# Interleaving VectorE's choice of the expert with the normalisation of its input, and an earlier start for the first expert product

### What does this kernel compute?

```python
def moe(x, gate_w, gate_b, W1, b1, W2, b2):
    logits = x @ gate_w.T + gate_b
    top = jnp.argmax(logits, axis=-1)
    onehot = jax.nn.one_hot(top, N_EXPERTS, dtype=x.dtype)
    h = jax.nn.relu(jnp.einsum('btd,ehd->bteh', x, W1) + b1)
    y = jnp.einsum('bteh,edh->bted', h, W2) + b2
    return jnp.einsum('bted,bte->btd', y, onehot)
...
x = x + moe(rmsnorm(x, norm2_w), gate_w, gate_b, W1, b1, W2, b2)
```

### What was edited?

VectorE's operations for one pass stay the same ones, in another order. Before: maximum, equal, rank, second maximum, equal for the three copies, cast (this signals `onehot_ready`), then `n2T`, `n2T_high`, `n2T_low`. After: maximum, equal, `n2T`, rank, `n2T_high`, second maximum, equal for the copies, cast (`onehot_ready`), `n2T_low`. `begun` issues an operation and gives back the count to wait for later. The mask signals its high part by itself, and the first product of a chunk waits for that alone; the second waits for both parts.

```diff
+        mask_high = signal("mask_high", NE)
...
                     pe.matmul(bank[:, 0:cols], high, x_high, start=True, stop=False)
+                    if c % NC == 0:
+                        pe.wait_ge(*mask_ready.at(item, c // NC + 1))
                     pe.matmul(bank[:, 0:cols], high, x_low, start=False, stop=False)
...
-                pe.wait_ge(*mask_ready.at(item, c // NC + 1))
+                pe.wait_ge(*mask_high.at(item, c // NC + 1))
...
+            def begun(ins):
+
+                ins.then_inc(dve_step.sem, 1)
+                return dve_step.at(0, next(steps))
...
-                for last in (False, True):
-                    then(V_.tensor_reduce(top[:, 0:tiles], scored, AX.X, ALU.max))
-                    copies = NPART if last else 1
-                    ins = V_.tensor_tensor(onehot[:, 0:tiles, 0:copies, :], scored.unsqueeze(2).to_broadcast([P, tiles, copies, NE]),
-                                           top[:, 0:tiles].unsqueeze(2).unsqueeze(3).to_broadcast([P, tiles, copies, NE]), ALU.is_equal)
-                    if last:
-                        V_.tensor_copy(choice[:, NOWN:NOWN + tiles], top[:, 0:tiles]).then_inc(onehot_ready.sem, 1)
-                    else:
-                        then(ins)
-                        then(V_.tensor_tensor(scored, onehot[:, 0:tiles, 0, :], rank[:, 0:tiles, :], ALU.mult))
+                then(V_.tensor_reduce(top[:, 0:tiles], scored, AX.X, ALU.max))
+
+            def at_top(item, copies):
+
+                scored = logit[:, 0:TILES, :]
+                return V_.tensor_tensor(onehot[:, 0:TILES, 0:copies, :], scored.unsqueeze(2).to_broadcast([P, TILES, copies, NE]),
+                                        top[:, 0:TILES].unsqueeze(2).unsqueeze(3).to_broadcast([P, TILES, copies, NE]), ALU.is_equal)
 
             def norm2(item):
 
-                i, cols = bank_of(item, "FROW"), OWN
+                i, cols, scored = bank_of(item, "FROW"), OWN, logit[:, 0:TILES, :]
+                equal = begun(at_top(item, 1))
                 dve.wait_ge(*filled(item, "FROW"))
                 dve.wait_ge(*read_out(item, "T_X2"))
                 V_.tensor_tensor(n2T[:, 0:cols], x2T[:, 0:cols], W[i][:, 0:cols], ALU.mult).then_inc(w_free[i].sem, 1)
-
-            def split_input(item):
-
-                cols = OWN
+                dve.wait_ge(*equal)
+                ranked = begun(V_.tensor_tensor(scored, onehot[:, 0:TILES, 0, :], rank[:, 0:TILES, :], ALU.mult))
                 dve.wait_ge(*read_out(item, "FROW"))
-                then(V_.tensor_scalar(n2T_high[:, 0:cols].bitcast(I32), n2T[:, 0:cols].bitcast(I32), high_bits[:, 0:1], None, ALU.bitwise_and))
+                high = begun(V_.tensor_scalar(n2T_high[:, 0:cols].bitcast(I32), n2T[:, 0:cols].bitcast(I32), high_bits[:, 0:1], None, ALU.bitwise_and))
+                dve.wait_ge(*ranked)
+                highest = begun(V_.tensor_reduce(top[:, 0:TILES], scored, AX.X, ALU.max))
+                dve.wait_ge(*highest)
+                at_top(item, NPART)
+                V_.tensor_copy(choice[:, NOWN:NOWN + TILES], top[:, 0:TILES]).then_inc(onehot_ready.sem, 1)
+                dve.wait_ge(*high)
                 V_.tensor_tensor(n2T_low[:, 0:cols], n2T[:, 0:cols], n2T_high[:, 0:cols], ALU.subtract).then_inc(n2T_split.sem, 1)
...
-                for dst, part in ((xe, n2T_high), (xe_low, n2T_low)):
-                    ins = V_.scalar_tensor_tensor(out=dst[:, e % 2, 0:cols].bitcast(F32R), in0=chosen[:, 0:cols], scalar=float(NE - e), in1=part[:, 0:cols],
-                                                  op0=ALU.is_equal, op1=ALU.mult)
-                ins.then_inc(mask_ready.sem, 1)
+                for dst, part, made in ((xe, n2T_high, mask_high), (xe_low, n2T_low, mask_ready)):
+                    V_.scalar_tensor_tensor(out=dst[:, e % 2, 0:cols].bitcast(F32R), in0=chosen[:, 0:cols], scalar=float(NE - e), in1=part[:, 0:cols],
+                                            op0=ALU.is_equal, op1=ALU.mult).then_inc(made.sem, 1)
```

More of the change, by code:

```diff
@@ L1688, in run @@
                     split(item, "qk".index(what[-1]))
-                elif what == "split_x":
-                    split_input(item)
                 elif what == "moments":
```

### What did one profiled run look like?

The page is one execution under the profiler, slowest core; times in us unless marked ns, Lnnn a source line. Parts: engine busy times, 40 slices in busy tenths (PEclk is TensorE's granted clock), DMA queues, the critical chain, the costliest instruction groups (busy, mean ns, idle before and its releaser), DMA issues.

```text
span 212.1 us, 3848 instructions; the slowest of 8 cores (208.0 to 212.1 us)
## 1 busy us (share of the span) xinstructions
PE 177.9 (84%) x1360; PEld 117.4 (55%) x1372; DVE 121.0 (57%) x471; ACT 92.0 (43%) x173; POOL 49.5 (23%) x123
## 2 busy tenths in 40 slices
PE   2799899579888888888999997789898879677994
PEld 1544466223343445568989965645444545445994
DVE  4459499898859454352383146365779694345110
ACT  3250734300414789746455626213344636512452
POOL 7690002500203315500201031014000536420000
PEclk9999999956799999999999999979999999999799
DMA  2579200000000000000000000000000000000000
GB/s 60 122 140 297 64 3 2 0 0 3 2 0 0 3 0 5 0 0 3 0 5 0 0 3 0 0 0 0 3 0 2 2 3 0 3 0 0 0 3 25
DMA packets 3770, 3.97 MB, mean 19 GB/s; under 512 B 1572, under 2 KB 3240, under 8 KB 3496
## 3 DMA queue, kind: packets, MB, share of 16 engines
q1 hardware_dynamic: 3752, 3.74, 7.3%
HBM read 3.60 MB, written 0.13 MB: 18 GB/s over the span
## 4 chain that ended last, share of the span: by engine, by line
PE 43%; DVE 29%; issue 12%; ACT 11%; DMA 2%; POOL 1%; SPq 0%; DVEq 0%; ACTq 0%; POOLq 0%
DVE score L1475 11%; PE score L1260 8%; ACT pT L808 6%; PE work L1200 6%; PE work L1065 4%; PE score L1223 2%; PE work L961 2%; PE score L1242 2%; PE score L1200 2%; PE work L943 2%; DVE row_max L1475 2%; DMA wdkv<-in_WdkvT 2%; PE work L945 2%; PE work L944 2%; PE work L929 1%
## 5 line engine op out<-in xcount | busy, mean ns | idle before, releaser
L808 ACT ACTIVATE pT<-score 128x768 f32<-128x768 f32 (+2 forms) x40 | 30.1, 814 | 31.2 <-PE score L1242 31.1
L1475 DVE CUSTOM_DVE_ANT_0 score<-score,mask_q 128x128 f32<-128x128 f32 (+3 forms) x64 | 29.2, 524 | 4.6 <-PE score L1223 4.6
L1260 PE MATMUL score<-w,hid 128*128 128x128 f32 x192 | 31.3, 288 | 0.3 <-ACT hid L901 0.2
L1260 PEld LDWEIGHTS score<-w,hid 128*128 128x128 f32 x192 | 26.0, 196 | 1.3 <-ACT hid L901 1.1
L901 ACT ACTIVATE hid<-work,b 128x256 f32<-128x256 f32 x38 | 18.0, 475 | 18.5 <-PE work L945 18.4
L1200 PE MATMUL work<-mask_q,ident_b 128*128 128x512 bf16 x77 | 24.0, 454 | 0.5 <-issue 0.4
L1223 PE MATMUL score<-ks,qs 32*128 32x256 f32 (+3 forms) x96 | 17.1, 440 | 6.6 <-DVE row_max L1475 4.1
L676 POOL TENSOR_SCALAR_AFFINE_SELECT pT<-pT 128x256 f32<-128x256 f32 x32 | 12.3, 418 | 36.7 <-ACT pT L808 36.7
L1475 DVE CUSTOM_DVE_ANT_0 score<-score,own_mask 128x512 f32<-128x512 f32 (+1 forms) x32 | 16.9, 590 | 4.4 <-PE score L1223 4.3
L1065 PE MATMUL work<-pT,v 128*32 128x256 f32 (+3 forms) x320 | 17.1, 336 | 1.2 <-DVE pT L1502 1.0
L696 POOL TENSOR_TENSOR pT<-pT,own_keep 128x128 int32<-128x128 int32 (+1 forms) x21 | 11.0, 553 | 26.1 <-ACT pT L808 26.1
(11 more groups left out here) (252 smaller groups left out, 301.8 us busy)
## 6 DMA issues: line engine op xcount, KB each, us to landing
hid<-in_W1T SPq DMA_DIRECT2D x1, 1024.0 KB
w<-in_W2T SPq DMA_DIRECT2D x1, 1024.0 KB, 10.9
x_rows<-in_x SPq DMA_DIRECT2D x1, 256.0 KB, 3.0
cos<-in_cos SPq DMA_DIRECT2D x1, 256.0 KB, 4.3
turned_sin<-in_sin SPq DMA_DIRECT2D x2, 128.0 KB, 4.3
own_cos<-in_own_cos SPq DMA_DIRECT2D x1, 128.0 KB, 10.5
own_turned_sin<-in_own_sin SPq DMA_DIRECT2D x2, 64.0 KB, 9.9
pick_own<-in_pick_own SPq DMA_DIRECT2D x1, 128.0 KB, 9.1
```

Of the source, the lines that this page charges most:

```text
L808: nc.scalar.activation(dst, src, ACT.Exp, scale=SCALE).then_inc(sc_free[i].sem, 1)
L1260: last = pe.matmul(accum_y[:, t * P:(t + 1) * P], hid[:, c % 4, t * P:(t + 1) * P], w2[:, c, :], start=False, stop=(c == NCH - 1 and t == ...
L1475: ins = V_.tensor_tensor_reduce(SC[i][:, j, to:to + cols], SC[i][:, j, to:to + cols], masks[:, T - cols:T], 1.0, LOWEST, ALU.add, ALU.max, ...
```

### What were the times without the change?

| what | value |
|---|---|
| median of the runs | 214.09 us |
| time of the profiled execution | 213.88 us |
| span of its slowest core | 212.1 us |
| TensorE busy | 177.9 us (84%) |
| VectorE busy | 121.0 us (57%) |
| ScalarE busy | 92.0 us (43%) |
| chain that ended last, by engine | PE 43%, DVE 29%, issue 12%, ACT 11% |
| `n2T` product (L1572), one | 0.41 to 0.42 us |
| `n2T_high` (L1578), one | 0.35 us |
| `n2T_low` (L1579), one | 0.43 us |
| mask of one part (L1591), one | 0.42 us |
| small operations of the choice, one | 0.16 to 0.18 us |

### What was expected?

TensorE takes its work in fixed order, so whatever idles it carries on. Last pass -0.14, second +0.3 and first +0.15 sum to about +0.3 us: 214.4 us, range 213.6 to 215.1.

### Faster or slower?

Run time stayed within half a per cent, up by 0.46%.

The changed kernel took 215.03 us (median of 15 executions, 214.56 to 215.77) against 214.24 us for the kernel before on the same chips. The ratio is 1.0046, 95% interval 1.003 to 1.0061: slower by 0.46%, or 0.98 us. The two medians differ by 0.79 us.

The account below looks back on a forecast made before the run.

Parts of the forecast that it names:

- Last pass: -0.14 forecast: Last pass: choice arrives 0.42 us later and holds the first mask (192.90, not 192.84); second product at 193.80, not 193.94.
- Second pass: +0.3 forecast: Second pass: VectorE waits for the spread factor, cast ends at 107.52, not 106.45; TensorE stands still about 0.3 us.
- First pass: +0.15 forecast: First pass: later cast brings T_OH and masks about 0.35 us later; second product's slack of 0.2 leaves 0.15 lost.
- only 0.14 of the 0.34 us is left of the split: Last pass: the mask split seems to offer 0.34 us; the later choice lets only 0.14 be given back.
- The sum taken as the change of the time: Whole kernel: -0.14 + 0.3 + 0.15, about +0.3 us, giving 214.4 us.
- The way to the other side that I named: First two passes' delays vanish in mixed-stream waits; last pass gains 0.34 us, keeps TensorE's clock up: 213.4 us; over 0.2% faster 0.20.

### Why was the prediction right or wrong?

I forecast 214.4 us, +0.3 us; the kernel took 215.03 us, slower by 0.46% (0.98 us, interval 0.3% to 0.61%). The direction was right, the size three times too small, and what was missing in the sum is the clock of the slowest core.

The main cause of the measured outcome: in the two passes of the first layer, the choice of the expert, which other work waits for, now comes behind VectorE's two wide operations, and that makes the first layer 0.60 us longer (21.08 to 21.67 us from VectorE's first row of the logits to its last addition for the first pass, the first finish). The last pass gives back 0.24 us, and with the later first layer one core or more runs at half clock for longer, which adds about 0.6 us to the slowest core. With the change in the last pass alone this stretch was 21.09 us and the kernel took 213.72 us against 214.28; with the new order alone, no split wait, it was 21.84 us and the kernel took 215.42 us.

Step by step:

- **Last pass: -0.14 forecast, -0.24 measured** (17.51 instead of 17.75 us, with the change there alone too). The choice was said to come 0.42 us later and to hold the first mask. The cast, VectorE's last operation of the choice, did come 0.40 later, but the products behind it began 0.22 us after its start instead of 0.34, so the mask started 0.07 earlier instead of 0.06 later. Why those products had been slower to start was not tested; six products that only keep TensorE running stand ahead of them, and by the rows they ended 0.34 us after the cast before the change (191.92 and 191.58) and 0.05 us ahead of it after (195.59 and 195.64). The second product, which waits for the low mask, then came 0.81 us after the first mask, not 0.90; but the third followed at 0.22 instead of 0.12 us.
- **Second pass: +0.3 forecast, +0.36 measured** (with the change there alone the stretch took 21.43 us). The mechanism is as forecast: VectorE stands waiting for the spread factor before it can go on with the choice, and TensorE stands waiting for the cast between full expert products.
- **First pass: +0.15 forecast, +0.24 measured** (0.60 less 0.36; no run had the change in this pass alone). The mask came 0.42 later, of which the split wait gave back 0.18; I had counted 0.35 and 0.20.
- **That only 0.14 of the 0.34 us is left of the split** was too low: the split wait alone gained 0.18 us in the first pass and 0.17 in the last, and the kernel took 213.77 us against 214.28 (interval of the ratio 0.9941 to 1.0004).
- **The sum taken as the change of the time** is the step that failed: what the change does to the clock of the slowest core was put at nothing. The path's sum, +0.3 us, is what the cores of the upper clock level show (119.28 to 119.56 us from the first logits to the last finish). But the time is that of the slowest of eight cores, and that core is one that runs at a lower mean clock. Before, its mean was 0.951 or 0.952 in 43 of 46 executions; after, 14 of 15 had a core at 0.941 or 0.942. In all executions of the changed kernel, cores at 0.95 had a median span of 212.6 us and those at 0.94 of 213.2 us; in the unchanged kernel those at 0.95 had 212.2 to 212.3. So, as an estimate from these medians, of 0.9 to 1.0 us some 0.3 to 0.4 is the path at equal clock, and about 0.6 the lower level. In the profiled execution of the changed kernel the step is larger: its two cores at 0.942 took 122.03 and 122.06 us from the first logits to the last finish, its core at 0.952 took 121.06; the slowest cores of the unchanged kernel's two traces took 120.76 and 121.13.

That a late choice brings the level is shown by a kernel that had only a delay in it, with old order and old waits: 0.90 us more in the first layer, mean clock down to 0.936 or 0.937 on a core in five of six executions, 2.6 us more on the slowest core, ratio 1.0134. (The delay both ends the first layer later and leaves TensorE idle in it; the two were not told apart.) Across the kernels the level goes with the length of that stretch: 20.90 and 21.08 us: never below 0.95; 21.43: below it in two of 11 executions; 21.67 and 21.84: in 24 of 26; 21.98: in five of six, and lower still. The level does not follow that stretch alone: with the change in the last pass only and the first layer at 21.09, the lowest clock was 0.957 or more in five of 12 executions, against three of 46. What the low clock costs depends on where it falls: the slowest core of the profiled execution of the changed kernel had three drops to half clock in the middle, which took 68.8 us instead of 66.3 and 66.7 on the slowest cores of the unchanged kernel's two traces, and none in the last pass's expert products: that pass took 17.51 us instead of 19.30, of which 0.24 is the change itself.

The Trainium skill, "TensorE: Matmul & The Clock Gate", Part 1: The HAM clock gate, names two states of TensorE's clock, 1.2 and 2.4 GHz. The traces agree: windows inside a drop show a granted clock of 0.50, windows outside it 1.00, and a window with 0.53 holds a drop's edge; a mean of 0.942 tells how much of the span lay in drops.

What stays open is what fixes the moment of a drop. Between 136 and 141 us TensorE was busy 3.24 of 5 us on the changed kernel's slowest core, and the clock fell right after; on the unchanged kernel's it was busy 3.19 of 5 us, and the clock did not fall. Busy time over these five microseconds doesn't tell the two apart, and nothing here shows what does.

The way to the other side that I named, the first two delays lost in waits of the mixed streams and the clock kept up in the last products, failed in its first half: both delays arrived in full at the first finish. In its second half it was right for the profiled core, whose last products ran at full clock, and wrong on where the drops would be instead.

### What carries over to other kernels?

When two chains share one in-order engine, put first the one that another busy engine waits for, and judge it for every place where the code runs: the new order by itself gained 0.06 us in the last pass, where the other chain ended last, and lost 0.76 us in the two passes where the choice did. When the metric is the slowest of several cores, sum the path on cores where the stretches at half clock fall alike, and then look at the lowest mean clock of many executions by itself; a change of a few tenths of a microsecond early on can cost more through it than through its waits. Two parts of a change are worth timing apart: the split wait alone gained 0.18 us in the first layer and 0.17 in the last pass, and the reordering alone lost, so that of the 0.24 us that both gained together in the last pass the smaller part is the order's.

### What did the runs show of the hardware that was not expected?

- A delay of 0.90 us in the first 110 us, and nothing else, made the slowest core 2.6 us slower in the median of six executions, with a lowest mean clock of 0.936 to 0.937 instead of 0.952 in five of them.
- Stage lengths repeat to within 0.05 us across cores, executions and two chips where the drops to half clock fall alike (14.04 to 14.09 us between the first two finishes on all 64 traced cores), so tenths of a microsecond can be read from single traces though whole times scatter by 1 us.
- The second of a chunk's three products, when it waits for the low mask, starts 0.05 to 0.06 us after that mask is written (197.20 and 197.25 in the last pass), where the first product started 0.14 us after the mask that it waited for (193.60 and 193.74 before the change). It is then 0.38 us long instead of 0.28, and the next one follows after 0.22 us instead of 0.12.
